# The second norm of a two-layer transformer made token by token inside the attention, with the inverse root on VectorE

### What is the reference?

```python
# x (1, 2048, 128): one attention with a norm, then DEPTH = 2 layers, then a last norm
x = _layernorm(x + _L0_attn_ref(x, ...))
def _layer(x, wqkv, qs, ksc, wo, lg, lb, w1, b1, w2, b2):
    q, k, v = split(shift_token(x) @ wqkv)            # 8 heads of 64
    q, k = rotary_xpos(l2norm(q) * qs, l2norm(k) * ksc)
    x = x + local_attention(q, k, v) @ wo             # windows of 64, own and previous one
    h = shift_token(x)
    mu, var = h.mean(-1), h.var(-1)
    h = (h - mu) / jnp.sqrt(var + 1e-05) * lg + lb    # the norm that is changed
    a, g = split(h @ w1 + b1)                         # 2 x 341
    return x + (a * gelu(g)) @ w2 + b2
```

### What does the change do?

- The norm is made from tokens by features. When four tiles of `xb` are there, TensorE transposes them (`spread`), VectorE takes `bn_stats` and `bn_aggr`, works out the inverse root of the variance by a seed from the float's bits and three Newton steps (11 small instructions on 128x4), and normalises; TensorE transposes back (`gather`), and ScalarE saves with scale and bias and makes the high part. Groups 0 to 2 do so inside the attention's steps (statistics in steps 6, 10, 14, roots and normalisation in 7, 11, 15), group 3 inside the feed-forward layer.
- The transposed tiles take two banks of PSUM, so the scores have two banks in place of four. The mask is no longer added by TensorE: VectorE adds it and takes the maximum in one `tensor_tensor_reduce` per head (eight per tile, in place of two `tensor_reduce`), writes the masked scores to SBUF, and the exponentials read them there.
- Table loads of ScalarE are issued by hand at ends of stages, and GpSimd's splitting of the next weights comes after the low parts of the first groups.

```diff
-            return ((2, 3), (5, 7))[u][b]
+            return (2, 3)[b]
...
-                def masks(t, T, u):
...
-                    for b in range(2):
-                        mm(ps[:, score_bank(u, b), :], ident_bf[:], (mask2_first if t == 0 else mask2)[:]...,
-                           start=True, stop=False, skip_group_check=True)
+                    after(pe, s_mx, 8 * T)
...
-                def centred(n):
-                    mm(norm_part(n), centre[:], xb[:, P * a:P * b], start=True, stop=True).then_inc(s_cp, 1)
-                def variance(n):
-                    mm(norm_part(n), average[:], sqf[:, P * a:P * b], start=True, stop=True).then_inc(s_vp2, 1)
+                def spread(n):
+                    for a in range(4):
+                        ins = tr(ps[:, h_bank(n), P * a:P * (a + 1)], xb[:, P * (4 * n + a):P * (4 * n + a + 1)], ident[:])
+                    ins.then_inc(s_sp, 1)
+                def gather(n):
+                    for a in range(4):
+                        ins = tr(ps[:, 7, P * a:P * (a + 1)], hn_tok[:, 4 * n + a, :], ident[:])
+                    ins.then_inc(s_cp, 1)
...
+                    if t % 4 == 2 and t >= 6:
+                        spread((t - 6) // 4)
+                    if t % 4 == 0 and t >= 8:
+                        gather((t - 8) // 4)
...
-                pe.wait_ge(s_ln, len(FFN_NORM_PARTS) * (l + 1))
...
+                        if j == 0:
+                            pe.wait_ge(s_xb, 2 * (TILES * (l + 1) - (c < 2)))
...
-                        act_fn(sc[u][:, P * c:P * (c + 1)], ps[:, score_bank(u, b), P * g:P * (g + 1)], ACT.Exp,
+                        act.wait_ge(s_mx, 8 * T + c + 1)
+                        act_fn(sc[u][:, P * c:P * (c + 1)], sc[u][:, P * c:P * (c + 1)], ACT.Exp, scale=-1.0,
...
+                def h_stats(n):
+                    for a in range(4):
+                        v.bn_stats(stats2[:, a, :], ps[:, h_bank(n), P * a:P * (a + 1)]).then_inc(s_bs2, 1)
+                    for a in range(4):
+                        v.bn_aggr(mean_var2[:, a, :], stats2[:, a, :]).then_inc(s_ba2, 1)
+                def inverse_root(n, k):
+                    if k == 0:
+                        v.tensor_scalar(half[:], mean_var2[:, :, 1], EPS, -0.5, ALU.add, ALU.mult).then_inc(s_rt, 1)
+                        return
+                    if k == 1:
+                        ins = v.tensor_scalar(root[:].bitcast(I), half[:].bitcast(I), -0.5, ROOT_SEED, ALU.mult, ALU.add)
+                    elif k % 3 == 2:
+                        ins = v.tensor_tensor(prod[:], root[:], root[:], ALU.mult)
+                    elif k % 3 == 0:
+                        ins = v.tensor_tensor(prod[:], prod[:], half[:], ALU.mult)
+                    else:
+                        ins = v.scalar_tensor_tensor(root[:], prod[:], 1.5, root[:], ALU.add, ALU.mult)
+                def normalise_h(n):
+                    for a in range(4):
+                        v.tensor_scalar(hn_tok[:, 4 * n + a, :], ps[:, h_bank(n), P * a:P * (a + 1)], mean_var2[:, a, 0:1], root[:, a:a + 1],
+                                        ALU.subtract, ALU.mult).then_inc(s_nt, 1)
...
-                        v.tensor_reduce(smax[:, u, PAIRS * b:PAIRS * (b + 1)], ps[:, score_bank(u, b), :].rearrange("p (c k) -> p c k", c=4),
-                                        AX.X, ALU.max, negate=True).then_inc(s_mx, 1)
+                        for g in range(PAIRS):
+                            c, s = PAIRS * b + g, ps[:, score_bank(u, b), P * g:P * (g + 1)]
+                            v.tensor_tensor_reduce(sc[u][:, P * c:P * (c + 1)], s, (mask2_first if t == 0 else mask2)[:]..., scale=-1.0,
+                                                   scalar=-NEG, op0=ALU.add, op1=ALU.min, accum_out=smax[:, u, c:c + 1]).then_inc(s_mx, 1)
+                            if t % 4 == 3 and t >= 7:
+                                inverse_root((t - 7) // 4, c)
...
                 def step(t, u):
                     if t < TILES:
                         maximum(t, T, u)
                     if t + 2 < TILES:
                         times_sin(t + 2, T + 2, u, 0)
+                    if rooting:
+                        inverse_root(n, 8)
                     if t >= 2:
                         save_out(t - 2, T - 2, u)
+                    if rooting:
+                        inverse_root(n, 9)
+                    if t >= 2:
                         residual(t - 2, T - 2)
+                    if rooting:
+                        inverse_root(n, 10)
                     if t + 2 < TILES:
                         times_sin(t + 2, T + 2, u, 1)
+                    if rooting:
+                        normalise_h(n)
+                    if t % 4 == 2 and t >= 6:
+                        h_stats((t - 6) // 4)
                     if t < TILES:
                         invert_sums(t, T, u)
...
-                for j in range(3):
-                    variance_log(j)
-                save_centred(3)
-                save_centred(4)
-                variance_log(3)
-                variance_log(4)
-                    act_fn(rs[:, part], rs[:, part], ACT.Exp, scale=-0.5).then_inc(s_rs, 1)
...
+                nc.scalar.preload_act_table(ACT.Exp)
...
+                    if t == TILES - 1:
+                        nc.scalar.preload_act_table(ACT.Gelu)
```

More of the change, by code:

```diff
@@ L32 @@
 EPS = 1e-5
-FFN_NORM_PARTS = ((1, 0, 4), (2, 4, 8), (3, 8, 12), (4, 12, 15), (5, 15, 16))
+ROOT_SEED = float(0x5f3759df - (1 << 22) - (1 << 30))
+ROOT_STEPS = 11
 CHUNK = 4
@@ L56, in build @@
         ident_bf = sb("ident_bf", [P, P], BF)
-        centre = sb("centre", [P, P])
-        average = sb("average", [P, P])
         mask1 = sb("mask1", [P, P + 1], BF)
-        mask2 = sb("mask2", [P, PAIRS, 2, WINDOW], BF)
-        mask2_first = sb("mask2_first", [P, PAIRS, 2, WINDOW], BF)
+        mask2 = sb("mask2", [P, 2, WINDOW])
+        mask2_first = sb("mask2_first", [P, 2, WINDOW])
         wqkv = sb("wqkv", [P, 3 * INNER])
@@ L119, in build @@
         sinv = sb("sinv", [P, 8])
-        eps = sb("eps", [P, 1])
-        hc, rs, hn, sqf = (arena[:, N * a:N * (a + 1)] for a in range(4))
+        stats2 = sb("stats2", [P, 4, 6])
+        mean_var2 = sb("mean_var2", [P, 4, 2])
+        half, root, prod = (sb(n, [P, 4]) for n in ("half", "root", "prod"))
+        hn_tok = arena[:, 0:N].rearrange("p (t d) -> p t d", d=D)
+        hn = arena[:, 2 * N:3 * N]
         ge, gu = big[:, 0:len(CHUNKS) * GROUP], big[:, N:N + len(CHUNKS) * GROUP]
[L125 to L128, removed]
+        hn_hi, hn_lo, gu_hi, gu_lo = (nc.alloc_sbuf_tensor_at(f"{n}", [P, N], R, offset=arena_at + 4 * N * a)
+                                      for a, n in ((3, "hn_hi"), (4, "hn_lo"), (6, "gu_hi"), (7, "gu_lo")))
+        qt_hi, kt_hi, qt_lo, kt_lo = hn_hi, hn_lo, gu_hi, gu_lo
         rope_tmp, roped = vs, v_tmp
@@ L163, in build @@
         s_vst = [sem("v_staged_0"), sem("v_staged_1")]
-        s_cp, s_hc, s_sqf, s_vp2, s_ln, s_rs, s_hr, s_hn = [sem(n) for n in (
-            "centred_in_psum", "centred_saved", "centred_squared", "var_in_psum", "var_log", "rstd_row", "hn_scaled", "hn_made")]
+        s_sp, s_bs2, s_ba2, s_rt, s_nt, s_cp, s_hn = [sem(n) for n in (
+            "h_spread_in_psum", "h_stats", "h_aggr", "root_step", "h_normed", "h_gathered_in_psum", "hn_made")]
         s_g, s_a, s_ge, s_gu, s_y2, s_xf = [sem(n) for n in (
@@ L184, in score_bank, with h_bank @@
         def score_bank(u, b):
-            return ((2, 3), (5, 7))[u][b]
-        def norm_part(n):
-            bank, a, b = FFN_NORM_PARTS[n]
-            return ps[:, bank, P * (a % 4):P * (a % 4) + P * (b - a)]
+            return (2, 3)[b]
+        def h_bank(n):
+            return 7 if n == GROUPS - 1 else 5
         def staged(l, t, u):
@@ L337, in _ @@
                         own = half == w
-                        v = m[a:b, :, half, :]
+                        v = m[a:b, half, :]
                         chain(g.affine_select(out=v, in_=v, compare_op=ALU.is_ge, fill=NEG, base=0,
-                                              pattern=[[0, PAIRS], [-1 if own else 1, WINDOW]],
+                                              pattern=[[-1 if own else 1, WINDOW]],
                                               channel_multiplier=1 if own else -1))
-            chain(g.memset(mask2_first[0:64, :, 1, :], NEG))
+            chain(g.memset(mask2_first[0:64, 1, :], NEG))
             chain(g.memset(ss[:], 1.0))
@@ L489, in residual_sum @@
                         return
-                    pool.wait_ge(s_hr, GROUPS * DEPTH)
+                    pool.wait_ge(s_hn, GROUPS * DEPTH)
                     pool.wait_ge(s_fs, GROUPS - 1)
@@ L500, in _ @@
                 hn_low(1)
+                if l + 1 < DEPTH:
+                    split_wqkv(l + 1)
+                hn_low(2)
                 for j in range(GROUPS):
+                    if j == 1:
+                        hn_low(3)
```

(126 more changed lines are left out.)

41 lines of the change are left out of this document (6 added, 35 removed).

### Where does the old version spend its time?

The page is one execution under the profiler, slowest core; times in us unless marked ns, Lnnn a source line. Parts: engine busy times, 40 slices in busy tenths (PEclk is TensorE's granted clock), DMA queues, the critical chain, the costliest instruction groups (busy, mean ns, idle before and its releaser), DMA issues.

```text
span 559.2 us, 12109 instructions
## 1 busy us (share of the span) xinstructions
PE 482.2 (86%) x4405; PEld 385.4 (69%) x4405; DVE 327.7 (59%) x651; ACT 352.7 (63%) x1011; POOL 322.7 (58%) x311
## 2 busy tenths in 40 slices
PE   6598999998798779999998597996799999994983
PEld 3367788886675668888885475775688888863752
DVE  1536645357599566666641654996665756534464
ACT  2315343333698577777786754993877777777564
POOL 6731010001389897878734475799878787552591
PEclk9859999998899799999999798998899999997896
DMA  8500000000923512222238000323022232310002
GB/s 292 135 0 2 2 1 1 0 2 2 206 113 114 141 40 79 76 79 78 81 108 154 0 1 1 132 114 122 3 77 78 78 92 82 91 41 1 0 2 75
DMA packets 42182, 37.69 MB, mean 67 GB/s; under 512 B 21986, under 2 KB 28428, under 8 KB 42124
## 3 DMA queue, kind: packets, MB, share of 16 engines
q1 hardware_dynamic: 42124, 36.92, 23.1%
HBM read 27.47 MB, written 9.44 MB: 66 GB/s over the span
## 4 chain that ended last, share of the span: by engine, by line
PE 49%; POOL 23%; issue 10%; ACT 6%; DVE 6%; SPq 4%; DMA 1%; POOLq 0%; ACTq 0%; DVEq 0%
POOL qk_all L424 5%; PE ps L559 5%; POOL big L431 4%; PE ps L726 4%; PE ps L705 4%; PE ps L717 4%; PE ps L585 3%; PE ps L667 3%; PE ps L694 3%; PE ps L783 3%; PE ps L784 3%; PE ps L785 3%; PE ps L574 3%; PE ps L668 2%; DVE nmax L1033 2%
## 5 line engine op out<-in xcount | busy, mean ns | idle before, releaser
L905 ACT ACTIVATE big<-ps,smax 128x128 f32<-128x128 f32 x256 | 90.6, 371 | 30.1 <-DVE smax L1179 30.1
L457 POOL TENSOR_TENSOR big<-big,sinv 128x1024 f32<-128x1024 f32 x32 | 60.7, 1898 | 54.6 <-DVE sinv L1185 54.6
L431 POOL TENSOR_TENSOR big<-qk_all,scaled 128x1024 f32<-128x1024 f32 x32 | 86.2, 2693 | 0.5
L667 PE MATMUL ps<-ident,big 128*128 128x128 f32 x256 | 65.7, 295 | 8.2 <-POOL big L431 8.0
L905 ACT ACTIVATION_READ_ACCUMULATOR big<-ps,smax 128x1 f32 x256 | 53.7, 210 | 0.0
L1179 DVE TENSOR_REDUCE smax<-ps 128x4 f32<-128x512 f32 x64 | 41.2, 686 | 15.3 <-PE ps L694 14.5
L667 PEld LDWEIGHTS ps<-ident,big 128*128 128x128 f32 x256 | 37.6, 147 | 16.5 <-issue 10.3
L911 ACT ACTIVATE big<-ps 128x512 f32<-128x512 f32 x64 | 38.8, 606 | 13.5 <-PE ps L705 13.2
L648 PE MATMUL ps<-wqkv_hi,hs_hi 128*128 128x512 f32 x96 | 40.6, 423 | 6.9 <-ACT v_tmp L879 2.9
L397 POOL CAST hs_hi<-x 128x128 fp32r<-128x128 f32 x16 | 4.7, 296 | 70.5 <-DVE x L1069 61.8
L585 PE MATMUL ps<-qk_all,big 128*128 128x128 f32 x272 | 39.6, 288 | 3.5 <-DVE big L234 2.1
(11 more groups left out here) (168 smaller groups left out, 1329.8 us busy)
## 6 DMA issues: line engine op xcount, KB each, us to landing
v_dram<-v_tmp SPq DMA_DIRECT2D x32, 256.0 KB, 2.0
vs<-v_dram SPq DMA_DIRECT2D x32, 256.0 KB, 2.8
vm<-v_dram SPq DMA_DIRECT2D x62, 128.0 KB, 3.1
scaled<-in_xpos SPq DMA_DIRECT2D x8, 512.0 KB, 7.1
qk_all<-in_rope SPq DMA_DIRECT2D x4, 512.0 KB, 7.6
wqkv<-in_w_qkv SPq DMA_DIRECT2D x2, 768.0 KB, 7.2
scaled<-in_x SPq DMA_DIRECT2D x4, 256.0 KB, 4.7
out<-qk_all SPq DMA_DIRECT2D x4, 256.0 KB, 2.3
```

The costliest lines, as they stand in the source:

```text
L431: g.tensor_tensor(tc[u].rearrange("p (s h) d -> p s h d", s=2), qk_all[:, t].rearrange("p (s h) d -> p s h d", s=2), scaled[:, 0, :, t:t + ...
L457: g.tensor_tensor(pr.rearrange("p (b k) -> p b k", b=8), sc[u].rearrange("p (b k) -> p b k", b=8), sinv[:, :, None].to_broadcast([P, 8, P] ...
L667: mm(ps[:, bank, P * g:P * (g + 1)], cos[:, c:c + P], ident[:], is_transpose=True, start=True, stop=False)
L905: act_fn(sc[u][:, P * c:P * (c + 1)], ps[:, score_bank(u, b), P * g:P * (g + 1)], ACT.Exp, bias=smax[:, u, c:c + 1], accum_out=ssum[:, c:c ...
```

### How long did it take before?

| what | value |
|---|---|
| median of 3 runs | 559.31 us (558.82 to 559.9) |
| the profiled execution's own time | 560.95 us |
| its span | 559.2 us |
| busy PE / DVE / ACT / POOL | 482.2 / 327.7 / 352.7 / 322.7 us |
| mean granted TensorE clock | 0.936 |
| chain of waits, by engine | PE 49%, POOL 23%, issue 10%, ACT 6%, DVE 6% |

### Did it help?

Run time went up by 2.6%.

The kernel after takes 572.38 us (median of 4 runs, 572.11 to 576.53) beside 559.07 us before (557.88 to 559.9): ratio 1.0257, 95% interval 1.0207 to 1.0308. It is slower. Its profiled span is 570.6 us against 559.2 us.

What follows compares the result with a forecast made beforehand. TensorE bounds the attention before, VectorE's ordered work after. Gains of 34 us against costs of 39 us in two layers give +5 us: 564 us, 8 times in 10 between 547 and 582 us.

Steps and rivals of the forecast that it cites:

- the plain work that the prediction had in mind: Attention, VectorE: added mask and norm work without any wait, 39 us in two layers.
- TensorE bounds the attention, and with the change VectorE would take over: Attention: TensorE busy 6.54 us per tile before; VectorE, in strict order with a projection wait, reaches 7.2 us after.
- a plain tile becomes 7.2 us: Attention tile: VectorE work of 6.0 us plus at least 1.2 us waiting for the output projection, 0.6 above before.
- the fused mask and maximum: Attention, VectorE: eight fused instructions per tile at 0.36 us with accumulator, 2.9 us replacing 1.4 us.
- The 8 us per layer: Attention: cost of tiles 0.6 us longer each, over 13 tiles.
- A group's norm: Attention, VectorE: statistics 1.7, small steps 2, normalisations 1.6 us; 5.3 us in full for two groups, 11.5 us per layer.
- the eleven steps, put at 2 us: Inverse root on VectorE: eleven small steps per group, 2 us together.
- The third group: Attention's last group: its norm adds little, as its steps have no rotary products; no separate size given.
- 10.1 us for the stretch behind the attention and 2.5 us for the norm's products: Between attention and feed-forward, and at the attention's end: both times are removed in each layer.
- A feed-forward layer that starts warm: Feed-forward, mean clock 0.90 before: a warm start saves 3 us, less 1 us for group 3's transposes.
- table loads: Taking table loads off the path saves an estimated 5 us, raising the two-layer gain from 29 to 34 us.
- the side that was given 55 chances in 100: Whole kernel: the change makes it slower, chance 0.55, against faster 0.40 and within 0.2% 0.05.

### Why was the prediction right in direction and short in size?

The main cause of the measured outcome, 572.38 us against 559.07 us, is a wait that the prediction did not have: the small steps of the inverse root stand where GpSimd is running its two long instructions (the scaling of the probabilities, 1.9 us, and its rotary product, 2.3 us), and a step of the root whose operands all lie in SBUF waits on VectorE for the end of the one that runs. In the attentions this strikes six tiles, three in each: in two of the three the first two steps, 0.17 us each when GpSimd is idle, take 1.9 and 2.2 us, and in the attention's last tile the second takes 1.7 us. Moving the eleven steps behind the residual, where GpSimd is idle, and changing nothing else, took the kernel to 559.46 us, 1.001 (0.9973 to 1.0047) of the kernel before. So the whole net loss went with the waits, and with them 12.9 us of the 25.8 us by which the two attentions had grown. The other 12.9 us are, as far as the runs tell them apart, the plain work that the prediction had in mind, and the stretches behind the attentions, 14.5 us shorter in the two layers, make up for them. The move also takes the plain length of the steps out from between the mask instructions, but that is the small part: with nine of the eleven steps left out where they stood, the tile of the root became only 0.5 to 0.9 us shorter.

The Trainium skill, page "SBUF — State Buffer", section "Who interferes with whom", states the rule: VectorE in a two-port mode, or with two SBUF inputs beside a GpSimd instruction that reads SBUF, contends with GpSimd, and whoever comes second waits for the whole instruction. The traces agree to a few hundredths of a microsecond: the steps end at 270.73 and 273.04 us, GpSimd's instructions at 270.71 and 273.01 us, and a step with one operand in PSUM passes in 0.14 us beside a running GpSimd. That the steps with one SBUF input ran in a two-port mode is shown by no row; it is how the rule would cover them.

Point by point:

- *TensorE bounds the attention, and with the change VectorE would take over.* It did so only where the norm is worked on. The step "a plain tile becomes 7.2 us" failed: the fused mask and maximum was put at 0.36 us, and 0.28 us plus 0.08 us for its accumulator is what the rows list, but the two overlap and the next one starts early: starts at 247.96, 248.17 and 248.38 us lie 0.21 us apart, so eight take 1.7 us and not 2.9. In the plain tiles TensorE stayed the bound and did gain from losing the masks: 6.06 us for a plain tile, 6.54 before. The 8 us per layer that were booked against the change for the plain tiles were not there.

```profile
247.96 0.29 DVE L1196 CUSTOM_DVE_ANT_0 big<-ps,mask 128x128 f32<-128x128 f32 x1
248.17 0.08 DVE L1196 DVE_READ_ACCUMULATOR2_ANT smax<- 128x1 f32 x1
248.17 0.29 DVE L1196 CUSTOM_DVE_ANT_0 big<-ps,mask 128x128 f32<-128x128 f32 x1
```

- *A group's norm (the norm of four tiles) costs 5.3 us where it cannot hide.* Four tiles with a group's statistics and root grew by 7.5 us (27.0 to 34.5), although the plain tiles shrank. The term that was too small is the eleven steps, put at 2 us as if nothing held them up: with two waits of 1.9 and 2.2 us and nine others of 0.15 us they took 5.4 us. With the steps moved to GpSimd's idle time, the four tiles took 30.6 us (227.9 to 258.6), 3.7 us over the kernel before. Against four plain tiles of the kernel after (24.2 us) that is 6.4 us, near the 5.3 us forecast (one of the four took 0.9 us more than the others before as well), where it was 10.2 us with the waits.
- *The third group costs little.* This does not hold, as far as the timelines show. Its root and normalisation stand in the last tile of the attention, and the inversion of that tile's softmax sums waits behind them in VectorE's order. In layer 1 it starts 10.4 us after the tile's first scores; in the kernel before it started 5.7 us after them (288.06 to 293.80 us). What follows from it in the attention's end is late with it:

```profile
309.81 0.19 DVE L1204 RECIPROCAL sinv<-ssum 128x8 f32<-128x8 f32 x1
```

- *10.1 us for the stretch behind the attention and 2.5 us for the norm's products come back per layer.* The gap did go, but from the last scores to the feed-forward layer 25.7 and 25.8 us became 18.0 and 18.4 us: 15.1 us in two layers, where 25 were booked. The late inversion, 4.7 us per layer, is about what is missing, but that is a reading and not a test: with the steps moved behind the residual the inversion came 1.1 us earlier, and the stretch still took 18.1 us. So the cause of the missing 10 us stays open.
- *A feed-forward layer that starts warm saves 2 us net per layer, table loads 5 us.* In the first 6 us the clock came as forecast: 0.76 before, 1.00 after. The time did not: from its first product to the next layer's scores 75.8 us became 77.3, and to the end of the kernel 43.9 became 44.8. From its first product to the next projection's the layer's mean clock rose only from 0.90 to 0.95, because it fell again near the end, after a wait of 2.28 us for GpSimd, as it did before; and with group 3's transposes, root and normalisation now in it, TensorE was busy 28.75 us in place of 28.30 in that stretch. What the table loads gave, no run shows: the start, 1.7 us earlier, is no measure of it, since it lies anywhere from 186.0 to 192.2 us in the kernel after and its variants.

The forecast of 564 us came near through errors that cancel: VectorE's plain tile too dear, the gains too large, and the wait on GpSimd missing. That the time lay in the range of 547 to 582 us, and on the side that was given 55 chances in 100, is luck as far as the mechanism goes: without the wait the same kernel is as fast as before (559.46 us). The trace of the kernel before shows such a wait already. There the rotary product on VectorE takes 0.69 us at times (as at 241.77 us) and 1.09 us at others, the latter where it was issued while GpSimd's scaling still ran (to 244.56 us):

```profile
242.66 1.90 POOL L457 TENSOR_TENSOR big<-big,sinv 128x1024 f32<-128x1024 f32 x1 [1.71 <-DVE sinv L1185]
244.01 1.09 DVE L1162 TENSOR_TENSOR big<-qk_all,scaled 128x512 f32<-128x512 f32 x1
```

### What carries over to other kernels?

Before small VectorE instructions are slipped between others, see what GpSimd runs in that moment: a 128x4 step can take as long as the GpSimd instruction beside it (2.18 us in place of 0.17), the profile books the wait as busy time with no idle ahead of it, and all that stands behind it in order is late too. Moving one such instruction only hands the wait to the next; put all of them where GpSimd is idle, which won back the loss here. To keep an operand of every one of them in PSUM may do too: three of the steps passed that way in 0.14 to 0.16 us, but no run had all of them so. And when work leaves a gap between stages for a pipeline inside one, look at its last piece: if that stands in the pipeline's last step, it can be on the path again.

### What did the runs show of the hardware that was not expected?

- A 128x4 `tensor_scalar` with SBUF input and SBUF output took 0.17 us with GpSimd idle and up to 2.18 us beside it; with input or output in PSUM it took 0.16 us beside the same GpSimd instruction. The fp32 and the int32 step behaved alike. Not every small SBUF instruction waits: in the feed-forward layer four `bn_aggr` (SBUF to SBUF) took 0.36 us together beside a running GpSimd instruction, and the `tensor_scalar` behind them 1.21 us.
- The fused `tensor_tensor_reduce` from PSUM with its accumulator read runs one per 0.21 us back to back, though its rows say 0.28 and 0.08 us.
- TensorE, idle for 4.75 us before the projection of a root's tile, then ran it in 2.05 us in place of 1.06 us, and the granted clock of that stretch was 0.82: the lower of the engine's two levels, 1.2 GHz, was granted for part of it in place of 2.4 GHz. The score products behind it took 1.99 us in place of 1.10 us. A wait of 4 us on VectorE thus cost about two microseconds more on TensorE.
